# Fewer completion signals from the matmuls, and layer-norm waits per buffer half, in a two-layer transformer kernel

## What was changed

A matmul signals only if it is the last of its accumulation (`stop`), and some of these do not signal either (`noinc`): of a pair in attention only the second head's does, and the bank of the first head gets that token. In the layer norm the sums of squares signal for every block (`"force"`), and the cast and the square wait for the last matmul that read the same half. In attention the tokens that the exponential and the mask product kept of the last readers of their buffers are now stored only at the last key step of a query chunk. The transposes behind the router are put into a function that is called at once.

```diff
-    def mmw(self, bank, fn, waits=(), start=True, stop=True, nowait=False):
+    def mmw(self, bank, fn, waits=(), start=True, stop=True, nowait=False, noinc=False):
...
-        tok = self.op("t", fn, ws, inc="mm")
+        do_inc = (stop and not noinc) or noinc == "force"
+        tok = self.op("t", fn, ws, inc="mm" if do_inc else None)
...
+        mm_war = {0: None, 1: None}
...
-                war = ("mm", k.cnt["mm"]) if (ccx >= 2 or qc > 0) else None
+                war = mm_war.get(slot)
...
-                k.mmw(1, lambda e, slot=slot, ccx=ccx:
+                mm_war[slot] = k.mmw(1, lambda e, slot=slot, ccx=ccx:
...
-                      waits=[tq], start=(ccx == 0), stop=(ccx == CC - 1))
+                      waits=[tq], start=(ccx == 0), stop=(ccx == CC - 1),
+                      noinc="force")
...
-                                   nowait=True))
+                                   nowait=True, noinc=(hh == 0)))
+                    k.pw[0 + j % 2] = smm[1]
...
-                                    start=first_d, stop=last_d, nowait=True)
+                                    start=first_d, stop=last_d, nowait=True,
+                                    noinc=(hh == 0))
+                    if last_d:
+                        k.pw[6] = dmm
                         if a:
                             econs[(hh, j % 3)] = dmm
                         else:
...
-                                         start=first_pv, stop=last_pv, nowait=True)
+                                         start=first_pv, stop=last_pv, nowait=True,
+                                         noinc=(hh == 0))
+                        if last_pv:
+                            k.pw[4] = pvmm
                             if pv_use is eb:
                                 econs[(hh, j % 3)] = pvmm
                             else:
```

More of the change, by code:

```diff
@@ L830, in emit_ffn, with emit_comb_back @@
         vop(lambda e: e.tensor_tensor(re(comb_tm[:]), re(ctm[:]), winb, ALU.mult))
[L831 to L841, removed]
+        comb_vt = vt
+        comb_state = {}
+        def emit_comb_back():
+            cevac = None
+            for b4 in range(4):
+                for j4 in range(4):
+                    tt = 4 * b4 + j4
+                    k.mmw(7, lambda e, tt=tt, j4=j4: e.transpose(
+                        P[7][0:16, j4 * 128:j4 * 128 + 128],
+                        comb_tm[:, tt * 16:tt * 16 + 16], sb["identf_sb"][:]),
+                        waits=[comb_vt], start=(j4 == 0), stop=(j4 == 3))
+                cevac = k.prd("s", 7, lambda e, b4=b4: e.copy(
+                    comb_fm[0:16, b4 * 512:b4 * 512 + 512], P[7][0:16, 0:512]))
+            comb_state["done"] = cevac
+        emit_comb_back()
         sl_free = {0: None, 1: None}
@@ L883, in emit_ffn @@
                 sl_free[sl] = tu
+            comb_done = comb_state["done"]
             for ee in range(NE):
```

## What the kernel has to compute

```python
x = x + attn_a(layernorm(x), ...)      # 16 heads of 64, rotary, softmax over all keys, then causal mask
x = x + ffn(layernorm(x), ...)         # shared gate/up/down, plus 16 routed experts, 4 per token
x = x + attn_b(layernorm(x), ...)      # 16 heads of 64, sliding window of 256, causal
x = x + ffn(layernorm(x), ...)
def layernorm(x, eps=1e-5):
    m = mean(x); v = var(x)            # over the 1024 features
    return (x - m) / sqrt(v + eps)
```

## Baseline

| what | value |
|---|---|
| median of 3 runs | 6309.32 us (6229.2 to 6354.61) |
| the profiled execution, its own time | 6179.97 us |
| its span, slowest core | 6178.1 us (all cores 6159.7 to 6178.1) |
| busy: PE, DVE, ACT | 64%, 34%, 20% of the span |
| the chain that ended last: PE, DVE, ACT | 56%, 19%, 6% |
| first cast of the first layer norm | 571.95 us after the start |
| granted TensorE clock, 2400 to 3560 us (mostly the first feed-forward) | 0.94 |
| granted TensorE clock, 3700 to 4760 us (most of attention b) | 0.62 |

### One profiled run, no edit

The page is one execution under the profiler, slowest core; times in us unless marked ns, Lnnn a source line. Parts: engine busy times, 40 slices in busy tenths (PEclk is TensorE's granted clock), DMA queues, the critical chain, the costliest instruction groups (busy, mean ns, idle before and its releaser), DMA issues.

```text
span 6178.1 us, 57034 instructions; the slowest of 8 cores (6159.7 to 6178.1 us)
## 1 busy us (share of the span) xinstructions
PE 3939.5 (64%) x18464; PEld 1600.2 (26%) x18464; DVE 2106.1 (34%) x3539; ACT 1264.6 (20%) x2310; POOL 10.0 (0%) x23
## 2 busy tenths in 40 slices
PE   0001466666666636898989845555656289898988
PEld 0000122222222202333333312222322034343433
DVE  0001544444544443212121235666564421212121
ACT  0000155544444321000101012222221110101010
POOL 0000000000000000000000000000000000000000
PEclk9999987778778858999999966655656599999999
DMA  9996100000000002333333300000000033333334
GB/s 128 125 109 73 34 8 9 9 9 9 9 2 1 14 9 83 118 134 119 126 119 132 122 22 16 11 6 6 6 3 14 13 125 127 119 129 116 130 116 163
DMA packets 72826, 405.55 MB, mean 66 GB/s; under 512 B 8384, under 2 KB 8768, under 8 KB 43872
## 3 DMA queue, kind: packets, MB, share of 16 engines
q1 hardware_dynamic: 70192, 343.11, 15.9%
q0 software_dynamic: 2352, 58.79, 8.6%
HBM read 452.26 MB, written 67.11 MB: 84 GB/s over the span
## 4 chain that ended last, share of the span: by engine, by line
PE 56%; DVE 19%; another core or an unknown queue 9%; issue 7%; ACT 6%; DMA 3%; DVEq 0%; ACTq 0%; POOL 0%; SPq 0%; POOLq 0%
PE P L898 9%; PE P L905 8%; PE P L946 7%; PE P L448 6%; ACT ebuf L589 4%; PE P L935 4%; DVE dinv L668 4%; PE P L579 3%; PE P L629 3%; DVE dinv L664 3%; PE P L863 3%; PE P L870 3%; PE P L536 3%; DMA sgsu<-sgsu_bf 2%
## 5 line engine op out<-in xcount | busy, mean ns | idle before, releaser
L589 ACT ACTIVATE ebuf<-P,bias_sb 128x512 bf16<-128x512 f32 (+1 forms) x1504 | 790.4, 666 | 858.5 <-PE P L579 858.5
L898 PE MATMUL P<-xn,eg 128*128 128x512 bf16 x2048 | 578.4, 434 | 0.2 <-DMA eg<-expgu_bf 0.2
L336 PE MATMUL P<-lnbf,ones_bf 128*128 128x512 bf16 x128 | 72.7, 568 | 724.3 <-ACT lnbf L326 724.3
L905 PE MATMUL P<-xn,eg 128*128 128x512 bf16 x2048 | 525.2, 402 | 0.0
L912 DVE TENSOR_TENSOR t2b<-silu_t,P 128x512 bf16<-128x512 bf16 x256 | 176.0, 688 | 912.0 <-PE P L905 905.7
L579 PE MATMUL P<-Qh,Kh 64*128 64x512 bf16 (+1 forms) x1504 | 306.9, 416 | 278.4 <-DVE aout L685 133.4
L946 PE MATMUL P<-hh,dw 128*128 128x512 bf16 x2048 | 452.5, 379 | 0.0
L448 PE MATMUL P<-xn,w 128*128 128x512 bf16 x1536 | 370.9, 408 | 51.5 <-DMA w<-aqm_bf 30.8
L910 ACT ACTIVATE silu_t<-P 128x512 bf16<-128x512 f32 x256 | 152.9, 597 | 1132.1 <-PE P L898 1128.1
L672 PE MATMUL P<-dinv,ones_bf 1*128 1x256 bf16 (+1 forms) x96 | 42.1, 438 | 439.7 <-DVE dinv L668 439.7
L664 DVE RECIPROCAL dinv<-P 1x256 bf16<-1x256 f32 (+1 forms) x96 | 218.7, 2279 | 272.1 <-PE P L629 272.1
(11 more groups left out here) (130 smaller groups left out, 3713.3 us busy)
## 6 DMA issues: line engine op xcount, KB each, us to landing
eg<-expgu_bf SPq DMA_DIRECT2D x128, 1024.0 KB, 4.9
sgsu<-sgsu_bf SPq DMA_DIRECT2D x128, 512.0 KB, 3.5
dw<-dwcc_bf SPq DMA_DIRECT2D x64, 1024.0 KB, 6.8
sd<-sd_bf SPq DMA_DIRECT2D x64, 512.0 KB, 3.7
expgu_bf<-expgu POOLq DMA_DIRECT2D x4, 4096.0 KB, 428.8
x<-xin SPq DMA_DIRECT2D x8, 1024.0 KB, 135.2
sgsu_bf<-sgsu POOLq DMA_DIRECT2D x1, 8192.0 KB, 294.8
dwcc_bf<-dwcc POOLq DMA_DIRECT2D x1, 8192.0 KB, 560.7
```

The source lines that it names most:

```text
L589: e.activation(eb, P[bnk][:, 0:QC], AF.Exp, bias=bias_sb[:, hh:hh + 1], scale=0.125),
L898: e.matmul(P[pp][:], eg_sl[sl][:, (h2 * 8 + ccx) * 128:(h2 * 8 + ccx) * 128 + 128], sb["xn"][:, ccx * S + q0:ccx * S + q0 + QCA], start=(c ...
L905: e.matmul(P[2 + pp][:], eg_sl[sl][:, 2048 + (h2 * 8 + ccx) * 128:2048 + (h2 * 8 + ccx) * 128 + 128], sb["xn"][:, ccx * S + q0:ccx * S + q ...
```

## Expected

The prediction took each layer-norm block to be bound by a serial cast, square and matmul chain of 2.09 us, ScalarE idle for 1.48. Sum: 6309 − 121 (layer norms) − some 5 (fewer waits, short matmuls) = 6183 us; range 6040 to 6260 us.

## Timing with the edit

Faster: a run takes 2.1% less time than it did.

Measured against the kernel before, the changed kernel takes 0.9786 of its time, with a 95% interval of 0.9722 to 0.985. The profiled execution took 6055.48 us, and its span is 6053.6 us where it was 6178.1 us: 124.5 us less, on the same work (18464 matmuls in both).

What follows compares the result with a forecast made beforehand.

Steps and rivals of the forecast that it cites:

- 1.05 us a block: Layer norms: two blocks share one 2.09 us chain of cast, square and matmul, saving 30 us each, 121 us in all.
- 8 us for each chunk after the first and 6 for the first: Layer norms: a later chunk saves 8 × 1.05 us, the first about 6, as its second block never waited.
- Barriers on both sides: Around the layer norms: barriers let all of the saving reach the end, 4 × 30 = 121 us, or 1.9%.
- a gain of over 2%: Whole kernel: faster by over 2% was given a chance of 0.48, within 2% 0.49, slower 0.03.
- The dropped signals: Matmuls: fewer signals should bring little; sixteen matmuls in 3.62 us showed no gap that a signal makes.
- fewer waits on ScalarE and short matmuls: Attention's fewer ScalarE waits, and short matmuls, may each give a few us; some 5 in the sum.
- The way to slower: Attention: pairs end one after the other, each of 752 key steps loses 0.4 us, 300 us lost, 6490 us; slower 0.03.
- the delay at 0.02 us: Attention: the first head's exponential waits for the second head's scores, about 0.02 us, as both heads run at once.

## Looking back

### Why the prediction was right

**The main cause.** The gain comes from the layer norm, where a wait for the wrong matmul is gone. In the kernel before, a cast into one half of the buffer waited for every matmul recorded so far, and so for the squares' matmul of the block just before, which reads the other half; one block took 2.09 us. With a wait for the last reader of its own half, two blocks fit into 2.09 us. The four layer norms fell from 513.9 to 394.9 us in the profiled executions, 119.0 of the 124.5 us by which the span fell. With that wait alone changed in the kernel before, the time was 0.9802 of it (0.9779 to 0.9826) and the layer norms 394.5 us. With the signals pruned and the old wait put back, they took 513.6 us, and the whole kernel 6165.09 us against 6167.16 to 6168.35.

**The size.** The prediction said 1.05 us a block, 30 us a layer norm, 121 us in all (four times 30 is 120). Measured were 30.4, 30.2, 28.4 and 30.0 us, 119.0 in all. It took 8 us for each chunk after the first and 6 for the first, whose second block never waited. The third layer norm shows both. From the first cast to the mean, the first chunk took 13.8 us (3590.0 to 3603.79) and takes 7.6 (3526.69 to 3534.32), 6.2 less. From the first cast of the second chunk to that of the third it was 32.29 us (3608.70 to 3640.99) and is 24.58 (3539.23 to 3563.81), 7.7 less. Barriers on both sides let every microsecond through to the end, as was said. It predicted 6183 us from a before of 6309.32, a ratio of 0.980; the ratio measured was 0.9786, and since its interval, 0.9722 to 0.985, holds 0.98, a gain of over 2% and one of a little less are both left standing. The range of 6040 to 6260 us tests little: it was wide enough to hold the 6179.97 us of the kernel before's own profiled execution, and that the median over all runs after the change, 6238.1 us, lies in it is luck in part, since 0.980 of the same median before, 6295.77, would be 6170. What bears the prediction out is the ratio and the 119.0 us in the layer norms.

**The dropped signals.** The prediction gave fewer waits on ScalarE and short matmuls a few microseconds, 5 in the sum; this is the term that the runs do not bear out. Attention a and b took 1470.1 and 1021.2 us with all signals beside the new layer-norm wait, and 1470.5 and 1020.0 without them. Exponentials that follow each other without idle time start 570 ns apart in attention a before and after. The matmuls on 128 columns in attention a, where a signal per matmul would weigh most, were busy for 76.2 us before and 76.6 after (1024 of them). The 5.5 us outside the layer norms are no more than cores of one run differ, and nothing is shown by them.

The Trainium skill's page "TensorE: Matmul & The Clock Gate" (Part 3, The cost: per-tile semaphore tail) says that when matmuls packed side by side in the array each increment a semaphore, the increments serialise, some 26 ns each. The trace agrees that they come one after the other, and has 34 ns: in the kernel before, the two increments of a pair of scores are recorded 34 or 35 ns apart in all 752 pairs, though the two matmuls start 6 ns apart (median). Attention drops 3184 signals here: 752 of scores, 1408 of denominators (1504 less one for each of 96 query chunks) and 1024 of values (1120 less 96). By the page's figure an estimate of the saving would be 3184 × 26 ns, 83 us, if each tail lay on the path. The runs show that they don't lie there: attention changed by 0.4 and 1.2 us. For the scores the trace shows why: the second head's exponential starts 570 ns after the first's and ScalarE was never idle before it (752 times), so a second signal that comes 34 ns after the first delays nothing. For the denominators and values the reason stays open.

**The way to slower.** The strongest rival was that the first head's exponential, which now waits for the second head's scores, starts a matmul later: 300 us over 752 steps. It did not happen, because the pair's two matmuls run side by side; the pair took 0.61 us before and after, where a single matmul of as many columns takes 0.59. The prediction put the delay at 0.02 us. In the trace's record of `mm`, the signal that the first head's exponential waits for came 386 ns after the start of a pair before the change and comes 406 ns after it now (medians of the largest group of pairs of one duration; 9 to 30 ns later in the other groups). The end of a query chunk shows the same for the denominators. Timeline of attention a, the last pair of denominators and the reciprocal that follows it, first of the kernel before, then of the changed one, where the reciprocal for the first head waits for the second head's matmul:

```profile
1341.55 0.59 PE L629 MATMUL P<-ebuf,ones_bf 128*1 128x512 bf16 x2 [0.78 <-ACT ebuf L589]
1342.25 3.35 DVE L664 RECIPROCAL dinv<-P 1x512 bf16<-1x512 f32 x1 [9.49 <-PE P L629]
```

```profile
1342.88 0.59 PE L633 MATMUL P<-ebuf,ones_bf 128*1 128x512 bf16 x2 [0.78 <-ACT ebuf L593]
1343.58 3.35 DVE L674 RECIPROCAL dinv<-P 1x512 bf16<-1x512 f32 x1 [4.94 <-PE P L633]
```

From the start of the pair to the reciprocal it is 0.70 us in both.

**What came back.** Nothing that the layer norms gave was lost later: attention and feed-forward kept their times within the spread of the cores, since each of these stages starts behind a barrier and merely starts sooner.

### What to carry to other kernels

A second buffer is worth nothing if the writer waits for a count that takes in the other buffer's reader; look for an engine that sits idle before a write, released by work that doesn't touch what it writes. Price such a wait by the whole chain from one write to the next, divide it by the number of buffers, and see which engine's own time a block comes next: here 2.09 us became 1.05 with two buffers, and 0.85, TensorE's time for two matmuls at 1.2 GHz, when the changed kernel was given four. Dropping a signal is not a gain in itself; look at what waits for it. Here the second signal of a pair came 34 ns after the first, and the exponential that waits for it came 570 ns after the first one in any case.

### What was not expected of the hardware

The granted TensorE clock in the layer norms rose. This is the view by stretches, of layer norms 2 to 4 (the first is left out, since the clock records of the kernel before begin behind it; stretch, its length, busy us of PE, PEld, DVE, ACT and POOL, then PEclk, DMA share, GB/s), of the kernel before and then of the changed one:

```profile
2170.70:2299.90 129.20, 36.22 (x64) 6.57 (x64) 65.58 (x108) 29.51 (x48) 0.00 (x0) 0.51 0.00 0
3590.00:3719.00 129.00, 35.37 (x64) 6.54 (x64) 65.58 (x108) 30.76 (x49) 0.00 (x0) 0.53 0.00 0
4740.80:4869.40 128.60, 36.22 (x64) 6.57 (x64) 65.58 (x108) 29.51 (x48) 0.00 (x0) 0.51 0.00 0
```

```profile
2141.50:2240.50 99.00, 27.34 (x64) 6.54 (x64) 65.28 (x108) 28.99 (x48) 0.00 (x0) 0.62 0.00 0
3526.70:3627.30 100.60, 27.91 (x64) 6.57 (x64) 65.31 (x108) 29.95 (x49) 0.00 (x0) 0.60 0.00 0
4646.60:4745.20 98.60, 26.75 (x64) 6.53 (x64) 65.31 (x108) 28.67 (x48) 0.00 (x0) 0.62 0.00 0
```

Before, nearly the whole of a layer norm ran at 1.2 GHz, a matmul taking 0.59 us. With the same 64 matmuls closer together the granted clock is 0.60 to 0.62, and in part of these stages a matmul takes 0.38 us, at 2.4 GHz. The second chunk of the third layer norm shows a rise that the kernel before does not have, here again first before, then after:

```profile
3623.00:3637.00 14.00, 7.62 (x14) 1.34 (x13) 2.91 (x7) 4.32 (x7) 0.00 (x0) 0.50 0.00 0
```

```profile
3553.00:3558.00 5.00, 4.72 (x10) 1.08 (x10) 1.99 (x5) 2.47 (x4) 0.00 (x0) 0.50 0.00 0
3558.20:3560.80 2.60, 1.70 (x6) 0.43 (x5) 0.85 (x2) 1.69 (x3) 0.00 (x0) 1.00 0.01 3
```

Before, PE was busy for 7.62 of 14.00 us and the clock stayed at 0.50; after, PE was busy for 4.72 of 5.00 us, and then the clock was 1.00. In the first chunk of the third layer norm, casts come in pairs that start at 3526.69, 3528.51 and 3530.39: 1.82 and 1.88 us for two blocks in place of 2.09. The prediction had reckoned with 2.09 us for two blocks throughout. The difference is small here: VectorE is busy for 65.3 of the 98.6 to 100.6 us of a layer norm after the change, and its subtractions in the normalising take 692 ns each before and after.
